# A two-layer top-32 attention and expert kernel: six score tiles, an earlier look at the flags, expert sums on GpSimd

**Profile.** The page is one execution under the profiler, slowest core; times in us unless marked ns, Lnnn a source line. Parts: engine busy times, 40 slices in busy tenths (PEclk is TensorE's granted clock), DMA queues, the critical chain, the costliest instruction groups (busy, mean ns, idle before and its releaser), DMA issues. The chain is left out here.

```text
span 5036.8 us, 108348 instructions
## 1 busy us (share of the span) xinstructions
PE 4299.9 (85%) x33333; PEld 2098.9 (42%) x33862; DVE 4269.4 (85%) x22968; ACT 4019.8 (80%) x5260; POOL 1157.3 (23%) x2649
## 2 busy tenths in 40 slices
PE   5879779999797999879889998987999799988775
PEld 2435235353443535344343534444353344534222
DVE  5478998988989898998989899898989989888782
ACT  2558769889697898879789898987989698898774
POOL 3122112222122222212222222222222122121111
PEclk8989989999998999999999999999999999999887
DMA  5332322323133232323323232331323233131110
GB/s 131 75 85 60 70 56 64 81 65 73 48 77 76 54 77 64 75 59 76 71 53 77 71 79 62 75 80 49 78 65 78 57 76 76 36 70 39 31 28 21
DMA packets 356926, 332.13 MB, mean 66 GB/s; under 512 B 102659, under 2 KB 313750, under 8 KB 356310
## 3 DMA queue, kind: packets, MB, share of 16 engines
q1 hardware_dynamic: 356310, 324.86, 27.2%
HBM read 217.55 MB, written 107.13 MB: 64 GB/s over the span
## 5 line engine op out<-in xcount | busy, mean ns | idle before, releaser
L988 DVE MAX8 cand<-s 128x8 f32<-128x67 f32 (+1 forms) x12288 | 1981.1, 221 | 119.7 <-DVEq L1131 71.3
L959 ACT ACTIVATE prob<-wide 128x1024 f32<-128x1024 f32 (+1 forms) x1792 | 1776.4, 1025 | 195.4 <-PE wide L654 86.1
L1074 DVE TENSOR_REDUCE part<-score 128x1 f32<-128x512 f32 x1536 | 1012.4, 678 | 198.0 <-PE score L608 86.2
L654 PE MATMUL wide<-q,k_att 128*128 128x256 bf16 (+1 forms) x6656 | 1017.0, 278 | 159.4 <-ACT s L940 64.2
L940 ACT ACTIVATE s<-wide 128x1024 f32<-128x1024 f32 (+1 forms) x1024 | 837.9, 841 | 283.4 <-DVEq L1131 197.2
L700 PE MATMUL att<-prob,v 128*9 128x256 f32 (+1 forms) x14336 | 1046.6, 383 | 12.1 <-ACT prob L959 6.0
L949 ACT ACTIVATE below<-wide 128x1024 bf16<-128x1024 f32 (+1 forms) x832 | 818.5, 1026 | 131.1 <-PE wide L654 126.9
L654 PEld LDWEIGHTS wide<-q,k_att 128*128 128x128 bf16 (+1 forms) x6656 | 560.4, 100 | 615.9 <-ACT s L940 218.8
L1315 POOL TENSOR_SCALAR flag<-cand,ends 128x24 bf16<-128x24 f32 x512 | 179.8, 351 | 2060.0 <-DVE ends L1013 1782.9
L608 PE MATMUL score<-k_scan,q 128*128 128x512 bf16 x1298 | 498.3, 398 | 81.6 <-DVE part L1074 32.9
L676 PE MATMUL wide<-below,minus_ident 128*128 128x512 bf16 (+1 forms) x1556 | 482.3, 388 | 92.7 <-ACT below L949 70.0
(11 more groups left out here) (167 smaller groups left out, 4881.5 us busy)
## 6 DMA issues: line engine op xcount, KB each, us to landing
k_scan<-k_stack SPq DMA_DIRECT2D x512, 150.1 KB, 3.3
k_stack<-split_b SPq DMA_DIRECT2D x576, 128.0 KB, 2.6
k_att<-k_stack SPq DMA_DIRECT2D x384, 192.0 KB, 3.4
ctxT<-in_ctx_dram SPq DMA_DIRECT2D x32, 800.5 KB, 5.0
q_stack<-split_b SPq DMA_DIRECT2D x192, 64.0 KB, 2.0
q<-q_stack SPq DMA_DIRECT2D x128, 96.0 KB
self_stack<-split_b SPq DMA_DIRECT2D x192, 64.0 KB, 2.0
k_self<-self_stack SPq DMA_DIRECT2D x64, 96.0 KB
```

What stands on the lines that cost most here:

```text
L654: r = tensor.matmul(ps[0:kc, j * S:(j + 1) * S], m.k_att[kn % 3][:, j, c0:c0 + kc], rows[:, j, :], start=(j % 2 == 0), stop=(l == 0), skip ...
L959: scalar.activation(pr[0:kc, :], ps[0:kc, :], ACT.Exp, scale=SCALE).then_inc(sem["wide_done"], 1)
L988: i = vector.max(cand[:, :, c], s[:, KCUT[c]:KCUT[c + 1]])
L1074: vector.tensor_reduce(m.part[:, QT * hh + qt, c:c + 1], score[i % 2][:, :], AX.X, ALU.max).then_inc(sem["score_max"], 1)
```

**Timings so far.**

| | before |
|---|---|
| median of 3 runs (range) | 5038.38 us (5035.5 to 5039.1) |
| the profiled execution's own time | 5038.72 us |
| its span | 5036.8 us |
| mean granted TensorE clock | 0.953 |
| TensorE busy | 4299.9 us (85%) |
| VectorE busy | 4269.4 us (85%) |
| ScalarE busy | 4019.8 us (80%) |
| GpSimd busy | 1157.3 us (23%) |

**Computes.**

```python
def _L1_xattn_ref(query, key, value, ...):            # the second attention: top 32 of 1601 keys
    scores = jnp.einsum('bhqd,bhkd->bhqk', q, k) / SCALE
    top_scores, top_idx = jax.lax.top_k(scores, 32)
    w = jax.nn.softmax(top_scores, axis=-1)
    top_v = jnp.take_along_axis(v[:, :, None, :, :], top_idx[..., None], axis=3)
    out = jnp.einsum('bhqk,bhqkd->bhqd', w, top_v)
...
def _L1_ffn_ref(x, ...):                               # self-attention plus linear experts
    ...
    combine = jnp.sum(jax.nn.one_hot(top_i, E, dtype=x.dtype) * top_g[..., None], axis=2)
    expert_out = jnp.einsum('bsd,edf->bsef', x, W_experts) + b_experts
    moe_out = jnp.einsum('bsef,bse->bsf', expert_out, combine)
    return attn_out + moe_out
...
x = x + jnp.tanh(g_xattn[0]) * _L0_xattn_ref(_layernorm(x), ctx_1024, ctx_1024, ...)   # full softmax
x = x + jnp.tanh(g_ffn[0])   * _L0_ffn_ref(_layernorm(x), ...)                         # 2 of 8 gelu experts
x = x + jnp.tanh(g_xattn[1]) * _L1_xattn_ref(_layernorm(x), ctx_1024, ctx_1024, ...)
x = x + jnp.tanh(g_ffn[1])   * _L1_ffn_ref(_layernorm(x), ...)
```

**Patch.**

`m.s` has six tiles in place of four. The reduce of `check` becomes a word of its own, `look`, placed earlier than `check`, which keeps the register load and the branch; PSUM's `small` comes free with the look. The reciprocal of `o_norm` becomes `o_rec`. `z_add` moves from VectorE (eight dependent multiply-adds) to GpSimd (one product over all experts, three halving sums, one sum into the accumulator). The lists of order of all five queues are new; most lags are as before. The output is computed from the same scores and flags.

```diff
+TILES = 6
...
-    z_max=("score_max", 1), n0_all=("n0_ready", 1), check=("checked", 2), least=("least_done", 5),
-    o_norm=("o_done", 2), x_add=("x_done", 1), route_best=("routed", 4), route_pick=("routed", 6),
-    v_add=("v_added", 1), z_add=("z_added", 8), b_o_add=("b_o_done", 1), zero_u=("u_zero", 1),
+    z_max=("score_max", 1), n0_all=("n0_ready", 1), look=("looked", 1), check=("checked", 1), least=("least_done", 5),
+    o_rec=("o_done", 1), o_norm=("o_done", 1), x_add=("x_done", 1), route_best=("routed", 4), route_pick=("routed", 6),
+    v_add=("v_added", 1), z_add=("z_added", 5), b_o_add=("b_o_done", 1), zero_u=("u_zero", 1),
...
     dve="""
-        v_add ln_stats.w rank ln_aggr.w n0_max rank n0_max v_add rank n0_max*2 check n0_max*3 o_norm.1 ln_scale.w
...
+        v_add ln_stats.w rank ln_aggr.w rank n0_max*2 v_add n0_max rank look rank n0_max o_rec.1 rank*2 ln_scale.w
+        o_norm.1 n0_max*5 v_add n0_max rank*2 v_add rank*2 n0_max check look check z_max v_add n0_max v_add n0_max
...
     pool="""
-        mark shift.0 split.w_k.1 mark*4 shift.1 ln_pow.z mark*2 split.z_qk*2 mark ln_pow.v mark*2 shift.0
+        mark shift.0 split.w_k.1 mark*4 shift.1 ln_pow.z mark*2 split.z_qk*2 mark ln_pow.v mark z_add mark shift.0
+        z_add split.w_k.0 mark*2 shift.2 shift.1 ln_pow.w mark*3 split.w_k.0 mark split.w_q ln_pow.u mark shift.2
...
-        "cut_add": 146, "c1": 160, "pv.1": 148, "n0": 78, "row_turn.0": 3, "s_1": 146, "w_k.1": 4, "flag": 41,
+        "cut_add": 146, "c1": 160, "pv.1": 148, "n0": 79, "row_turn.0": 3, "s_1": 146, "w_k.1": 4, "flag": 41,
...
-        m.s = [sb(f"s{n}", [P, NK]) for n in range(4)]
+        m.s = [sb(f"s{n}", [P, NK]) for n in range(TILES)]
...
-                        elif drain == "check":
-                            q.wait_ge(sem["checked"], before(drain, *of) + 1)
...
-                        if tile >= 4:
-                            q.wait_ge(sem["checked"], after("check", (tile - 4) // 8, (tile - 4) % 8 // QT))
-                        scalar.activation(m.s[tile % 4][:, a0:a0 + wd], ps[:, 0:wd],
+                        if tile >= TILES:
+                            past = tile - TILES
+                            q.wait_ge(sem["checked"], after("check", past // 8, past % 8 // QT))
+                        scalar.activation(m.s[tile % TILES][:, a0:a0 + wd], ps[:, 0:wd],
...
+                    elif name == "look":
+                        q.wait_ge(sem["small_full"], after("flag", *key))
+                        if before("check", *key):
+                            q.wait_ge(sem["checked"], before("check", *key))
+                        vector.tensor_reduce(m.many[:, :], small[0:1, 0:QT * (KC + 1)], AX.X,
+                                             ALU.max).then_inc(sem["looked"], 1)
+
                     elif name == "check":
                         g, pair = key
-                        done, tile = before(name, *key), scan_tile(g, QT * pair)
-                        q.wait_ge(sem["small_full"], after("flag", *key))
-                        if done:
-                            q.wait_ge(sem["checked"], done)
-                        vector.tensor_reduce(m.many[:, :], small[0:1, 0:QT * (KC + 1)], AX.X, ALU.max).then_inc(sem["checked"], 1)
-                        q.wait_ge(sem["checked"], done + 1)
+                        tile = scan_tile(g, QT * pair)
+                        q.wait_ge(sem["looked"], after("look", *key))
                         vector.reg_load(many_reg, m.many[0:1, 0:1])
                         with vector.If(vector.snap(many_reg, min_val=0, max_val=P) > 0):
...
-                    elif name == "o_norm":
-                        l, g = key
-                        b, j0 = divmod(g, G)
+                    elif name == "o_rec":
                         done = before(name, *key)
...
                         vector.reciprocal(m.rec[:, :, :], pv[:, :, :, HD]).then_inc(sem["o_done"], 1)
+
+                    elif name == "o_norm":
...
-                        q.wait_ge(sem["o_done"], done + 1)
+                        q.wait_ge(sem["o_done"], after("o_rec", *key))
...
-                    elif name == "z_add":
...
-                        for e in range(E):
-                            w = r.one[:, t, e:e + 1]
-                            if e:
-                                q.wait_ge(sem["z_added"], done + e)
-                            i = vector.scalar_tensor_tensor(r.acc[:, t, :], y[:, e * D:(e + 1) * D], w, r.acc[:, t, :],
-                                                            ALU.mult, ALU.add)
-                            i.then_inc(sem["z_added"], 1)
...
+                    elif name == "z_add":
...
+                        gpsimd.tensor_tensor(y.rearrange("p (e d) -> p e d", e=E), y.rearrange("p (e d) -> p e d", e=E),
+                                             r.one[:, t, :].unsqueeze(2).to_broadcast([P, E, D]),
+                                             ALU.mult).then_inc(sem["z_added"], 1)
+                        for i, half in enumerate((4 * D, 2 * D, D)):
+                            q.wait_ge(sem["z_added"], done + i + 1)
+                            gpsimd.tensor_tensor(y[:, 0:half], y[:, 0:half], y[:, half:2 * half],
+                                                 ALU.add).then_inc(sem["z_added"], 1)
+                        q.wait_ge(sem["z_added"], done + 4)
+                        gpsimd.tensor_tensor(r.acc[:, t, :], r.acc[:, t, :], y[:, 0:D], ALU.add).then_inc(sem["z_added"], 1)
```

More of the change, by code:

```diff
@@ L84 @@
     pe="""
[L85 to L109, removed]
+        pv.1 w_k.0 rw_turn.v c1 n0 c1 mix_bias.v n0 s_1 v_w2 s_1 n0 cut_add v_w2 cut_add z_score c1 pv.1 flag c1 s_1
@@ new lines @@
+        pv.1 c1 cut_add n0 row_turn.2 pv.1 n0 v_w1 pv.1 v_w1 n0 row_turn.1 n0 c1 v_w2 s_0 n0 c1 n0 v_w2 s_0 pv.0 s_0
+        n0*2 c1 flag pv.0 s_0 w_v.0 u_turn.1 n0 s_0 v_w1*2 ln_turn.w n0 pv.0*3 s_0 n0*2 c1 v_w2 w_k.0 s_0 pv.0 s_0
+        n0*2 s_0 pv.0*2 w_q s_0 n0 s_0 pv.0 c1 v_w2 s_0 v_w1*2 z_score flag pv.0*2 c1 v_w2 s_0 s_z n0 v_w2 s_z n0
+        pv.0*2 s_1 n0 s_1 pv_z*2 cut_add u_turn.0 z_score*2 cut_add w_v.0 z_score c1 u_turn.2 s_1 n0 s_1 pv.1
+        cut_add row_turn.2 cut_add n0 z_score c1 pv.1 c1 n0 s_1 n0 s_1 pv.1 ln_turn.u cut_add n0 cut_add row_turn.0
@@ new lines @@
+        pv.1 c1 n0 w_k.0 pv.1 c1 s_1 z_score s_1 z_score cut_add n0 cut_add flag n0 u_q c1 n0 s_1 n0 pv.1 z_score
+        cut_add n0 s_1 pv.1*2 cut_add w_v.0 n0 c1 s_1 n0 row_turn.2 s_1 cut_add pv.1 cut_add n0 c1 pv.1 n0 c1 s_1
+        flag c1 cut_add pv.1*2 s_z pv.1 c1 row_turn.1 n0 s_z s_0 n0 pv_z c1 n0 u_turn.1 s_0 n0 pv_z w_k.0 n0 s_0*2
+        pv.0*3 c1 s_0 pv.0 s_0 n0 s_0 pv.0 s_0 n0*2 u_turn.2 s_0 pv.0 s_0 pv.0*2 flag s_0 pv.0*2 w_v.0 c1 s_0 pv.0
+        s_0 n0*2 s_z pv.0*2 c1 s_z n0 c1 pv_z s_1 u_turn.0 s_1 z_score*2 cut_add n0 cut_add pv_z c1 flag s_1
@@ new lines @@
+        u_turn.2 s_1 pv.1 cut_add z_score cut_add n0 c1 n0 z_score c1 s_1 n0 s_1 pv.1 cut_add pv.1 cut_add c1 n0
+        pv.1 c1 row_turn.2 n0 s_1 n0 s_1 pv.1 cut_add row_turn.0 n0 cut_add n0 s_1 pv.1 s_1 n0 cut_add pv.1 cut_add
+        pv.1 flag c1 n0 w_k.1 pv.1 c1 s_1 n0 s_1 n0 cut_add n0 cut_add n0 c1 pv.1 n0 c1 s_1 n0 s_z cut_add n0 pv.1*2
+        s_z pv.1 flag s_0 n0 c1 pv_z*2 n0 s_0 u_turn.1 w_k.1 s_0 pv.0 s_0 n0 c1 pv.0 row_turn.1 s_0*2 pv.0*2 s_0
+        u_turn.2 c1 pv.0*2 c1 s_0 n0 s_0 n0 pv.0 s_0*2 pv.0*2 c1 flag pv.0 s_0 n0*2 s_0 pv.0*2 c1*2 pv.0 s_1 n0 s_1
@@ new lines @@
+        cut_add n0 cut_add n0 w_k.1 c1 pv.1 s_1*2 pv.1 n0 cut_add n0 u_turn.0 cut_add n0 s_1 pv.1 s_1 n0 flag
+        cut_add n0 cut_add n0 row_turn.0 c1 pv.1 c1*2 pv.1 c1 s_1 n0 s_1 pv.1 cut_add*2 n0 pv.1 w_k.1 s_1*2 pv.1
+        cut_add n0*2 cut_add s_1 flag n0 s_1 pv.1 cut_add*2 n0*2 c1 pv.1 c1 n0 c1 s_1 pv.1*2 cut_add n0 s_0 n0 pv.1
+        c1 w_v.1 s_0 u_turn.1 pv.0 s_0 n0 s_0 pv.0 flag c1 n0*2 s_0 pv.0 s_0 n0 o_turn.1 s_0 pv.0*3 c1 n0 row_turn.1
+        s_0 n0 s_0 o_proj.1 c1 s_0 pv.0*3 c1 w_v.1 s_0 pv.0 s_0 n0 s_0 ln_turn.z pv.0 s_1 n0 s_1 flag pv.0 cut_add
@@ L110 @@
+        pv.0 cut_add n0 z_v c1 n0 u_turn.0 w_v.1 c1 n0 o_turn.0 n0 c1 z_qk route.z c1 z_qk n0 s_1*2 pv.1*2 n0
+        cut_add*2 o_proj.0 w_v.1 s_1*2 flag pv.1 cut_add n0*2 rw_turn.z cut_add z_moe n0 mix_bias.z c1*2 ln_turn.v
+        pv.1 c1*2 route.v s_1 n0 s_1 pv.1 row_turn.0 cut_add pv.1 cut_add n0 z_moe s_1 z_score*2 s_1 pv.1 cut_add
+        pv.1 flag cut_add v_w1 n0 v_w1 n0 z_score""",
     act="""
-        exp_1 v_gelu*2 rw_copy.v w_k_out.0 c1_out mix_start.v cut c1_out cut exp_1*2 c1_out*2 cut row_minus.2 exp_1
@@ L112 @@
-        c1_out v_gelu row_minus.1 v_gelu c1_out exp_0 att_copy.1 c1_out exp_0*2 c1_out exp_0 w_v_out.0 exp_0
-        v_gelu*2 ln_copy.w c1_out exp_0*3 w_k_out.0 exp_0 c1_out exp_0 w_q_out exp_0*2 v_gelu*2 c1_out exp_0 exp_z*2
+        exp_1 v_gelu*2 w_k_out.0 rw_copy.v c1_out mix_start.v c1_out cut*2 exp_1*2 c1_out*2 cut exp_1 row_minus.2
```

(119 more changed lines are left out.)

**After the run.** The edit saved 2.5% of the run time.

| | before | after |
|---|---|---|
| median | 5036.94 us (5029.44 to 5039.1, 4 runs) | 4911.66 us (4908.66 to 4915.79, 4 runs) |
| span of the profiled execution | 5036.8 us | 4910.1 us |
| VectorE busy | 4269.4 us | 4203.5 us |
| ScalarE busy, and idle (span less busy) | 4019.8, 1017 us | 4014.6, 895 us |
| GpSimd busy | 1157.3 us | 1312.9 us |

The ratio is 0.9754, with a 95% interval of 0.9738 to 0.9771: 125 us faster. ScalarE does the same work in both, so its idle time shows the whole gain, 122 us.

What follows compares the result with a forecast made beforehand. No single engine was taken to bound the kernel; TensorE and VectorE pace each other through two score banks. A fifth to a quarter of 190 us of VectorE plus some of 25 us gave about 60 us, to 4978 us, range 4915 to 5035.

Steps and rivals of the forecast that it cites:

- Shortening VectorE's work returns only part, a fifth to a quarter: From 250 to 4250 us no single engine sets the time; a fifth to a quarter of 190 us off VectorE returns.
- Half of the 170 us of drains comes back: At 256 checks VectorE empties between reduce and branch, 0.67 us each; an earlier look was estimated to return 85 us.
- The sums cost GpSimd about 5 us each, 160 us in all, and are free there: GpSimd takes over 32 expert sums, about 5 us each, 160 us on a mostly idle engine, so free.
- The forecast of 106 us taken from VectorE: Expert sums leaving VectorE: 91.1 us of work and 14.9 us idle before them, 106 us in all.
- Six tiles give back some 3 us at each of eight repeated selections, 25 us: At eight repeated selections, some 22 us each, six tiles return perhaps 3 us each, 25 us; the repeated work is unchanged.
- the stop itself: During a repeated selection TensorE soon stops at a full score bank anyway, limiting what six tiles give back.
- The other side: the orders make TensorE wait behind VectorE, near 5065 us: TensorE waits behind later checks and a longer GpSimd chain, costing more than VectorE's relief; near 5065 us, slower 0.09.

**Why the prediction was wrong.**

Forecast was 4978 us (4915 to 5035), 60 us faster; it came to 4912 us, 125 us faster and just outside the range. The direction was right and the size was not.

**The main cause.** The new orders (made for six tiles) and the relief of VectorE pay only together. With the new orders and six tiles alone the kernel took 5076 us, 44 us more than before (0.9% slower). Within them, taking the drain out of the checks (other work between the reduce of the flags and the branch on it) brought 91 us, moving the expert sums to GpSimd brought 83 us, both brought 165 us, to 4912. Within the old orders steps of the same kind brought 8 us, minus 7 us and, together and with six tiles, nothing (5035 us). Some 40 us lost on the orders and 165 gained on what they let through make the 125. Why the old orders absorb the relief is shown only as far as the waits go: they turn into waits for TensorE.

**"Shortening VectorE's work returns only part, a fifth to a quarter."** This is the step that failed. The reasoning, that engines busy 92, 89 and 88% of a stretch share the pace, gave one ratio for the whole change. Neither set of orders has it. In the old ones the ratio is about zero: the relief is 27 us of busy time, 15 us of idle time ahead of the sums and 131 us of drains (VectorE's waits for itself, for its queue and for nothing that the profile shows fell from 197 us to 66), 173 us, and VectorE's waits for TensorE rose by 158 us. In the new ones it is about 0.8: 50 us of busy time, 29 us ahead of the sums and 129 us of drains (181 us to 52), 208 us, for 165 us of time. The waits of TensorE's weight loads for VectorE show the difference: in the old orders 398 us, and 405 with the relief; in the new ones 441 us, and 359 with it.

**"Half of the 170 us of drains comes back."** Too low. With work between the reduce and the branch the waits ended by VectorE's own queue fell from 186 us to 7. With its waits for itself and those with no releaser, which hold a part of the drains, it is 197 us to 52, some three quarters. With one word between them in the old orders 70 us of the 197 were left, but there the reduce, now earlier, waited 76 us more for the matmul that adds the flags. The forecast gave no reason for a half.

**"The sums cost GpSimd about 5 us each, 160 us in all, and are free there."** The cost was right: 1.90 + 1.27 + 0.73 + 0.46 + 0.45 = 4.8 us each, and GpSimd's busy time rose by 156 us. Free it was not: small operations of VectorE (the router's) that ran beside the sums took up to 1.3 us instead of 0.2, 35 us in all after the change, 52 us in the old orders. The forecast of 106 us taken from VectorE was too high by that. In the old orders ScalarE also waited 33 us for the sums to give back a buffer; in the new ones it never did.

**"Six tiles give back some 3 us at each of eight repeated selections, 25 us."** ScalarE's work inside these stretches grew by 25 us, from 12.7 to 37.5: eight stretches of 22 us from the first repeated operation, last lines of the busy times by stretch, before and after (PE, PEld, DVE, ACT, POOL):

```profile
sum 176.00, PE 18.29 PEld 6.37 DVE 172.93 ACT 12.70 POOL 9.18; mean PE 2.29 PEld 0.80 DVE 21.62 ACT 1.59 POOL 1.15
```

```profile
sum 176.00, PE 31.00 PEld 15.09 DVE 172.93 ACT 37.46 POOL 24.22; mean PE 3.88 PEld 1.89 DVE 21.62 ACT 4.68 POOL 3.03
```

It is work done earlier, not time gained for certain. With the old orders, six tiles and all the relief ScalarE did 28.5 us in these stretches and the time did not move. And the stop itself stays: VectorE is still busy 21.6 of 22 us with the repeated selection, and TensorE still stands at a full bank (its longest wait for VectorE is 22.0 us, 23.0 before).

**"The other side: the orders make TensorE wait behind VectorE, near 5065 us."** A loss of nearly this size was there, by the first half of that mechanism: without the relief, and with the sums still on VectorE, the new orders took 5076 us, and TensorE's weight loads waited 43 us more for VectorE than before. It cannot have been the longer GpSimd chain, which that kernel leaves out. In the kernel after it was overlaid by the relief. That 5076 us is near the 5065 us is a coincidence: that figure was meant for the whole change, with the relief in it.

The new orders were in the forecast only as a risk. What they add was left at zero, although the look, the reciprocal and the check had been made words of their own so that orders could place them.

**What to carry to other kernels.**

In this kernel of fixed queues, taking work off an engine was worth nothing until the order was fitted to the new durations, and the order fitted to them lost time without them: judge the two together, and run each alone before believing either. Ask of each wait that is to go which wait stands behind it: in the old orders 127 us of VectorE's drains went, and 100 us came back as waits for TensorE. The branch on a computed value cost VectorE 0.67 us each time, and little once other work stood between its reduce and the branch.

**What the runs showed of the hardware.**

Small VectorE operations took longer beside a wide GpSimd operation. One instance in the kernel after (timeline):

```profile
2439.54 2.62 POOL L1326 TENSOR_TENSOR hid<-hid 128x512 f32<-128x512 f32 x3
2439.77 0.17 DVE L1217 TENSOR_TENSOR v_s<-small,b_route_v 128x16 f32<-128x16 f32 x1
...
2440.24 0.59 DVE L1223 TENSOR_SCALAR v_neg<-v_best 128x2 f32<-128x2 f32 x1
...
2441.57 0.68 DVE L1077 TENSOR_REDUCE part<-score 128x1 f32<-128x512 f32 x1
```

`v_neg` has 2 elements in a partition; in 16 executions it took 168 ns at least and 582 in the median. With the sums back on VectorE it took 170 in the median and 171 at most. The MAX8 and the maxima from PSUM beside the same sums kept their 220 and 677 ns. `v_s`, which reads one operand from PSUM, kept its 164 ns. The slowed ones are a one-input tensor_scalar and cast and operations with two SBUF operands. The Trainium skill, GPSIMD Engine Reference, section "Key points", says that GpSimd shares its SBUF interfaces with VectorE and contends with VectorE instructions in a 2-port performance mode or with two SBUF inputs. The trace agrees for the operations with two SBUF operands, which were slowed (the sum into `v_one` took 506 ns in the mean, 174 before), and for `v_s`, which was spared. That `v_neg` and the cast run in such a mode is not shown by a run.
